# Decoder layer with experts: six of eight blocks of the shared first layer as jobs inside attention, keys and values of cross-attention made once

## The diff under test

Of the eight hidden blocks of the shared first layer, blocks 0 to 5 of batches 0 to 5 become jobs `g1` and `g3` in the attention turns 2 to 7, two turns after the batch's own heads. Their gate is written as tanh, its low part is made on GpSimd, and it is stored to DRAM by SyncE and loaded again for the second layer. The weights of blocks 0 to 5 are split in turn 1. The last two batches, and blocks 6 and 7 of all, stay in the shared stage, which has 120 units instead of 192, 42 of them in the last turn. Keys and values of all eight contexts are made in turn 0, stored to DRAM, and loaded once per batch; the jobs `ctxT`, `k`, `cv` leave the other turns.

```diff
 REST_STEPS = {
-    "ctxT": (0,),
-    "k": (2,),
-    "cv": (3,),
...
+CONTEXT_STEPS = {
+    "ctxT": (1, 2, 3, 4, 5),
+    "k": (8, 9, 11, 12, 14, 15, 17, 18),
+    "cv": (24, 30, 34, 40, 46)}
+
+HIDDEN_STEPS = {
+    "g1": (2, 9, 17, 33, 47, 53),
+    "g3": (4, 13, 18, 36, 50, 58)}
...
+NF = 6
+HIDDEN_LOW_LAG, HIDDEN_STORE_LAG = 3, 5
...
-GROUP_UNITS = 24
-UNITS = B * GROUP_UNITS
-EXPERT_UNIT, POSITIONS_UNIT = 68, 72
+BLOCKS = [tuple(range(NF, FT))] * (B - 2) + [tuple(range(FT))] * 2
+UNIT_TABLE = [(g, i) for g in range(B) for i in range(2 * len(BLOCKS[g]) + 2 * TT)]
+UNITS = len(UNIT_TABLE)
+REST_UNITS = 42
+UNITS_AT = [[u for u in range(REST_UNITS) if u * (H * TT) // REST_UNITS == k] for k in range(H * TT)]
+EXPERT_UNIT, POSITIONS_UNIT = 46, 50
...
 # jobs_of
+            if hidden:
+                for k, job in HIDDEN_JOBS:
+                    steps[k].append(job)
+            if heads and not rest:
+                for k, job in CONTEXT_JOBS:
+                    steps[k].append(job)
...
 # SyncE
+                def load_context(t):
...
+                    for j in range(HG):
...
+                        sp.dma_start(k_diag[rows, :, :, j * S:j * S + S], src).then_inc(k_loaded, 16)
...
+                    sp.dma_start(c_values[:].rearrange("s h a d -> s (h a d)"), src).then_inc(cv_loaded, 16)
+
+                def store_gate(t, j):
+
+                    if j - HIDDEN_STORE_LAG in HIDDEN_STEPS["g3"]:
+                        f = HIDDEN_STEPS["g3"].index(j - HIDDEN_STORE_LAG)
+                        wait_apart(sp, gate_low, t.hidden * NF + f + 2, sp_waits)
...
+                        sp.dma_start(dst, g16[:]).then_inc(gate_stored, 16)
...
 # GpSimd
+                def split_gate(t, f):
+                    pool.wait_ge(gate_high, t.hidden * NF + f + 1)
+                    nc.gpsimd.tensor_tensor(g16[:, 1], gate[:], g16[:, 0], ALU.subtract).then_inc(gate_low, 1)
...
 # ScalarE
+                    elif name == "g1":
+                        act.wait_ge(gate_low, t.hidden * NF + i + 1)
+                        ins = nc.scalar.activation(gate[:], src[:], ACT.Tanh, scale=0.5 / WSCALE)
...
+                    if name == "g3":
                         act.wait_ge(job_done, t.done((name, i)))
+                        act.wait_ge(gate_stored, t.hidden * (NF * 16) + i * 16 + 16)
+                        nc.scalar.activation(g16[:, 0], gate[:], ACT.Copy).then_inc(gate_high, 1)
...
 # VectorE
+                    elif name == "g1":
+                        ins = nc.vector.scalar_tensor_tensor(gate[:], gate[:], 1.0, src[:], ALU.add, ALU.mult)
+                    elif name == "g3":
+                        wait_apart(dve, job_done, t.done(("g1", i)), dve_waits)
+                        ins = nc.vector.scalar_tensor_tensor(gate[:], src[:], 0.5 / (WSCALE * WSCALE), gate[:], ALU.mult, ALU.mult)
...
 # TensorE
+                    elif name in ("g1", "g3"):
+                        w = ("g1", "g3").index(name)
+                        ins = product(out[:], lambda c: ffn.w13[:, i // 2, 0, i % 2, w, c], lambda c: ffn.w13[:, i // 2, 1, i % 2, w, c],
+                                      lambda c: xT[:, 0, c], lambda c: xT[:, 1, c])
```

More of the change, by code:

```diff
@@ L300, in build_attention @@
         qT = sb("qT", [P, 2, NG, T], F16)
-        ctxT = sb("ctxT", [P, 2, KT, S], F16)
-        k_sum = sb("k_sum", [P, NG, S], F32)
+        ctxT = c_probs.rearrange("p a h s -> p (a h s)").bitcast(F16).rearrange("p (h c n) -> p h c n", h=2, c=KT)
+        k_all = sb("k_all", [P, 2, NG, CONTEXTS], F16)
+        cv_place = Placed(field, FIELD["k_all"] * SLOT + 2 * NG * CONTEXTS * 2, 5 * SLOT)
+        cv_rows = [cv_place.take([P, 2, H, VW], F16) for _ in range(3)]
+        gate, g16 = sb("gate", [P, T], F32), sb("g16", [P, 2, T], F16)
         k_diag = sb("k_diag", [P, 2, NG, HG * S], F16)
@@ L414, in turns @@
             n_first, h_first = count_jobs(jobs_of(True, False, True))
[L415 to L419, removed]
+            n_second, h_second = count_jobs(jobs_of(True, True, True))
+            n_full, h_full = count_jobs(jobs_of(True, True, True, True))
+            n_last, h_last = count_jobs(jobs_of(True, True, False, True))
+            n = h = len(START_JOBS)
+            body(Turn(0, 0, True, False, True, n, h))
+            n, h = n + n_first, h + h_first
+            body(Turn(1, 1, True, True, True, n, h))
+            n, h = n + n_second, h + h_second
+            with eng.Fori(0, 2) as i:
                 for k in range(2):
                     done = i * 2 + k
[L422 to L425, removed]
+                    body(Turn(done + 2, k, True, True, True, done * n_full + n, done * h_full + h, hidden=done,
+                              piece=i if k == 0 else None, pieces_before=i + 1 if k == 1 else None))
+            n, h = n + 4 * n_full, h + 4 * h_full
+            body(Turn(6, 0, True, True, True, n, h, hidden=4, piece=2))
+            n, h = n + n_full, h + h_full
+            body(Turn(7, 1, True, True, False, n, h, hidden=5, pieces_before=3))
+            body(Turn(8, 0, False, True, False, n + n_last, h + h_last))
         def count_jobs(jobs):
@@ new lines, in shared_piece, with shared_chunk @@
+                        sp.dma_start(piece_of(ffn.sw_dram, t.piece), piece_split.rearrange("p h n -> p (h n)")).then_inc(piece_stored, 16)
+                def shared_chunk(j):
+                    if j in CHUNK_LOAD_STEPS:
+                        q = CHUNK_LOAD_STEPS.index(j)
+                        if q == 0:
+                            sp.wait_ge(later_low, len(later_raw))
+                        else:
+                            sp.wait_ge(chunk_low, q)
+                        sp.dma_start(chunk_raw, ffn.sw[q]).then_inc(chunk_loaded, 16)
@@ new lines, in first_loads @@
+                def first_loads(t, j):
+                    if j == LATER_LOAD_STEP:
+                        sp.wait_ge(job_ready, t.done(("ctxT", CONTEXT_TILES - 1)))
+                        load_later(["wo", "xwq"])
+                    if j == LAST_LOAD_STEP:
+                        sp.wait_ge(later_low, 1)
+                        load_later(["xwo"])
+                    if j == CONTEXT_STEPS["k"][-1] + CONTEXT_STORE_LAG:
+                        sp.wait_ge(job_done, t.done(("k", 2 * NG - 1)))
+                        sp.dma_start(k_dram, k_all.rearrange("p h m n -> p (h m n)")).then_inc(k_stored, 16)
+                    if j - CONTEXT_STORE_LAG in CONTEXT_STEPS["cv"]:
+                        i = CONTEXT_STEPS["cv"].index(j - CONTEXT_STORE_LAG)
+                        rows, n = context_tile(i)
+                        sp.wait_ge(job_done, t.done(("cv", i)))
+                        sp.dma_start(cv_dram[rows], cv_rows[i % 3][0:n].rearrange("p h a d -> p (h a d)")).then_inc(cv_stored, 16)
@@ new lines, in load_context @@
+                def load_context(t):
+                    if t.rest:
+                        sp.wait_ge(job_ready, t.done(("cy", 2 * TT - 1)))
+                    else:
+                        sp.wait_ge(ones_set, 6)
+                        sp.wait_ge(k_stored, 16)
+                        sp.wait_ge(cv_stored, 16 * CONTEXT_TILES)
+                    for j in range(HG):
+                        rows = slice(j * HD, j * HD + HD)
+                        src = k_v[:, rows]
+                        src = src[t.b] if isinstance(t.b, int) else src[bass.ds(t.b, 1)].rearrange("o p h m s -> (o p) h m s")
+                        sp.dma_start(k_diag[rows, :, :, j * S:j * S + S], src).then_inc(k_loaded, 16)
+                    src = cv_v[t.b] if isinstance(t.b, int) else cv_v[bass.ds(t.b, 1)].rearrange("o s n -> (o s) n")
+                    sp.dma_start(c_values[:].rearrange("s h a d -> s (h a d)"), src).then_inc(cv_loaded, 16)
@@ L498, in body @@
                             transpose_probs(t, j)
-                            if t.rest and t.ahead:
+                            if not t.rest:
+                                first_loads(t, j)
+                            if t.chunks:
+                                shared_chunk(j)
+                            if t.piece is not None:
                                 shared_piece(t, j)
+                            if t.hidden is not None:
+                                store_gate(t, j)
+                            if j == CONTEXT_LOAD_STEP:
+                                load_context(t)
                     else:
                         sp.wait_ge(y_ready, B * H * TT)
-                        sp.wait_ge(piece_stored, 7 * 16)
+                        sp.wait_ge(piece_stored, 3 * 16)
+                        sp.wait_ge(gate_stored, (B - 2) * NF * 16 + 16)
                         ffn.sp_start(sp)
@@ L510, in body @@
                         ffn.sp_load_xT(sp, 1)
-                        for u in range(H * TT):
+                        for u in range(REST_UNITS):
                             ffn.sp_unit(sp, u)
@@ L515, in body @@
```

(86 more changed lines are left out.)

301 lines of the change are left out of this document (178 added, 123 removed).

## The program it belongs to

```python
x = x + attention(layernorm(x))            # causal; scores from a rank-64 latent, one 64x64 matrix per head
x = x + cross(layernorm(x), ctx)           # ctx is (8, 77, 512)
#   K = ctx @ Wk.T + bk;  V = ctx @ Wv.T + bv;  Q = xn @ Wq.T + bq;  softmax(Q K / sqrt(32)) V @ Wo.T + bo
x = x + ffn(layernorm(x))
#   shared = (silu(xf @ sw1) * (xf @ sw3)) @ sw2          # 512 -> 1024 -> 512, every token
#   routed = top 2 of 8 experts by sigmoid(router) + bias, each gelu(xf @ ew1[e]) @ ew2[e], weighted
#   ffn = shared + routed
```

## Where the time went without the edit

| what | before |
|---|---|
| median of 3 runs | 2312.51 us (2308.92 to 2314.02) |
| profiled execution, its own time | 2315.07 us |
| span of that execution | 2313.3 us |
| TensorE matmul busy | 2005.7 us, 87% |
| VectorE, ScalarE, GpSimd busy | 1211.5, 1083.1, 836.5 us |
| mean granted TensorE clock | 0.95 |
| moved by DMA | 245.58 MB |
| first matmul of the shared first layer | at 1283.5 us |
| first product of the routed stage | at 1860.5 us |

### Profiler output for the unedited kernel

The page is one execution under the profiler, slowest core; times in us unless marked ns, Lnnn a source line. Parts: engine busy times, 40 slices in busy tenths (PEclk is TensorE's granted clock), DMA queues, the critical chain, the costliest instruction groups (busy, mean ns, idle before and its releaser), DMA issues. The chain is left out here.

```text
span 2313.3 us, 47788 instructions
## 1 busy us (share of the span) xinstructions
PE 2005.7 (87%) x15882; PEld 1148.0 (50%) x15883; DVE 1211.5 (52%) x2526; ACT 1083.1 (47%) x2094; POOL 836.5 (36%) x906
## 2 busy tenths in 40 slices
PE   4668878868878878878788999999999989999997
PEld 2335555545545545545555545544444445555553
DVE  3546866756757757667668335355432223333332
ACT  2765765756657656657667324223321122222221
POOL 3865334334354344353443110006400034444442
PEclk9789989979989989989899999999999999999999
DMA  6563583564564654644756410195731135454543
GB/s 186 87 121 67 95 178 82 96 145 85 95 150 91 123 112 91 139 100 91 161 141 116 135 55 19 69 156 129 219 132 43 72 87 88 85 90 83 90 84 58
DMA packets 431292, 245.58 MB, mean 106 GB/s; under 512 B 374008, under 2 KB 374008, under 8 KB 426464
## 3 DMA queue, kind: packets, MB, share of 16 engines
q1 hardware_dynamic: 393440, 157.53, 33.8%
q0 software_dynamic: 18176, 37.83, 9.2%
q10 hardware_dynamic: 19456, 47.40, 6.7%
HBM read 95.46 MB, written 63.32 MB: 69 GB/s over the span
## 5 line engine op out<-in xcount | busy, mean ns | idle before, releaser
L558 POOL TENSOR_TENSOR dead<-dead 128x128 f16<-128x128 f32 (+3 forms) x512 | 412.2, 812 | 603.6 <-ACT dead L666 603.6
L664 ACT ACTIVATE dead<-bank,field 128x128 f32<-128x128 f32 (+3 forms) x512 | 270.2, 528 | 174.5 <-DVE field L864 159.3
L666 ACT ACTIVATE dead<-bank,field 128x128 f16<-128x128 f32 (+3 forms) x512 | 271.3, 530 | 0.0
L864 DVE TENSOR_REDUCE field<-bank 128x1 f32<-128x128 f32 (+3 forms) x512 | 241.3, 475 | 44.5 <-PE bank L1042 42.2
L356 DVE SCALAR_TENSOR_TENSOR field<-bank,field 77x512 f16<-77x512 f32 (+2 forms) x272 | 178.8, 679 | 154.4 <-ACT field L600 152.9
L928 PE MATMUL bank<-field 128*128 128x512 f16 (+4 forms) x800 | 224.9, 307 | 31.4 <-DVE field L818 24.5
L929 PE MATMUL bank<-field 128*128 128x512 f16 (+4 forms) x800 | 224.2, 306 | 0.0
L930 PE MATMUL bank<-field 128*128 128x512 f16 (+4 forms) x800 | 224.2, 306 | 0.0
L1690 PE MATMUL bank<-field,dead 128*128 x576 | 219.1, 380 | 2.3 <-DVE dead L1636 1.6
L1691 PE MATMUL bank<-field,dead 128*128 x576 | 219.0, 380 | 0.0
L1692 PE MATMUL bank<-field,dead 128*128 x576 | 218.8, 380 | 0.0
(11 more groups left out here) (195 smaller groups left out, 4489.8 us busy)
## 6 DMA issues: line engine op xcount, KB each, us to landing
field<-in_ew SPq DMA_DIRECT2D x16, 1024.0 KB, 7.5
dead<-dead SPq DMA_TRANSPOSE x512, 3.0
field<-in_x ACTq DMA_DIRECT2D x8, 1024.0 KB, 10.9
x<-field ACTq DMA_DIRECT2D x8, 1024.0 KB, 4.8
xn<-field ACTq DMA_DIRECT2D x8, 1024.0 KB, 6.3
xn_transposed<-field ACTq DMA_DIRECT2D x8, 1024.0 KB, 6.5
dead<-in_x ACTq DMA_DIRECT2D x7, 1024.0 KB, 8.0
field<-x SPq DMA_DIRECT2D x7, 1024.0 KB, 5.6
```

The lines of the kernel that those rows point to most:

```text
L558: nc.gpsimd.tensor_tensor(low_of(probs16, j), probs_of(j), high_of(probs16, j), ALU.subtract).then_inc(probs_low, 1)
L664: nc.scalar.activation(probs_of(k).rearrange("p n t -> p (n t)"), src, ACT.Exp, bias=bias, scale=1.0).then_inc(exp_done, 1)
L666: nc.scalar.activation(high_of(probs16, k).rearrange("p n t -> p (n t)"), src, ACT.Exp, bias=bias, scale=1.0).then_inc(exp_done, 1)
L864: nc.vector.tensor_reduce(neg_max[:, k % STEPS:k % STEPS + 1], score_bank[k % BANKS][:, 0:n], AX_X, ALU.max, negate=True).then_inc(max_don ...
```

## A guess before measuring

TensorE was taken to set the pace, with some 30 us idle per attention turn and none to speak of in the shared stage. -186 + 15 + 90 + 15 - 10 = -76 us, so 2237 us, range 2180 to 2300.

## On the chip

Change in run time: -0.63%.

| what | before | after |
|---|---|---|
| median of 16 runs each | 2311.85 us | 2295.86 us (2290.14 to 2309.68) |
| ratio, with its 95% interval | 1 | 0.9937 (0.9923 to 0.9950) |
| span of the profiled execution | 2313.3 us | 2306.0 us |
| first matmul of the shared first layer in the shared stage | 1283.5 us | 1443.9 us |
| first product of the routed stage | 1860.5 us | 1853.3 us |

The change is faster by 16 us, 0.63%, where 76 us were predicted. So what is said of the steps does not hang on that execution.

A forecast was written before the change was run, and what follows sets the result against it.

The forecast's parts named there:

- The time taken out of the shared stage: Shared stage behind attention: 864 matmuls leave at 0.215 us each, 186 us less, with 15 us given back.
- the allowance of 15: Shared stage: 15 us given back because expert loading, stores, scatters and reloaded gates share a shorter stage.
- The step that failed: Six attention turns: of net 27 us added, 12 fall into idle time and higher clock; 15 remain, 90 in all.
- The guess of 12: Attention turns: about 12 us of added work per turn absorbed by idle time and a higher clock.
- its strongest way to be slower: Attention turns: nothing filled, serial gate chain stalls 15 us more each; 252 us, about 2400 us total; slower: chance 0.09.
- The likely case: Whole kernel: 76 us less, 2237 us, with 15 us more in each of six attention turns.
- The 30 us of idle time in a turn: Attention turns: TensorE idle some 30 us each, in many short waits for bank copies and transposed probabilities.
- A higher clock: Attention turns: part of the 12 us absorbed per turn comes from a clock above the granted 0.92.
- Turn 0, with all keys and values: First attention turn: making all keys and values there costs some 15 us.
- Two turns without new blocks: Two attention turns that receive no moved blocks gain about 10 us together.
- The time named for idle time wholly filled: Whole kernel: near 2170 us if TensorE's idle time in attention were filled wholly.

The follow-up runs named there:

- the second execution: The changed kernel run once more, unaltered, for a second profile: 2300.3 us (one run), profiled span 2298.5 us.

## Looking back

### Why the prediction was right in direction and wrong in size

**The main cause.** Moving 36 blocks of the shared first layer into attention gained nothing: it took 161 to 163 us from the end of the kernel and put 168 to 173 us into attention, in the two executions that were profiled. With only the other half of the change, keys and values made once, the kernel takes 2295.5 us; with both halves it takes 2295.9 us. The 16 us that were measured are those of the keys and values. The blocks' matmuls did fill some of TensorE's idle time, 9.6 us a turn, and the waits that came with them gave back 9.5.

**The time taken out of the shared stage was nearly right.** 171 us were predicted (864 matmuls of 0.215 us, less 15 us for waits); the stretch from the first shared product to the first routed one went from 577.0 to 409.4 us, 167.6 less. From the first shared product to the end of the kernel it is 167.7, and 7.1 of these came with the keys and values alone, which no longer stand in the last turn; the blocks alone took 161 to 163 us there, 8 to 10 less than predicted. TensorE's idle time in the stretch grew from 12 to 27 us, the size of the allowance of 15, though that was given for crowded transfers. No run tested what those waits are. The trace puts 4.7 us of them down to VectorE, which makes the gates' low parts, and 7.9 us to jobs of the last turn; 5.4 us stand ahead of the first product of the second layer without a releaser in the trace, and end 6.7 us after SyncE issued the load of the stored gates, so that one may be a transfer.

**The step that failed: 12 of 27 us per turn would fall into idle time, leaving 15 us a turn and 90 us in all.** Turns 2 to 6 grew by 26.5 us each and turn 7 by 17.3, 150 us together (144 in the second execution). This one term is 54 to 60 us off, and the whole prediction 60 (76 predicted, 16 measured). What it had at nothing is the price of the new waits. It hid two terms of nearly equal size:

- Filling. Against turns of 158.4 us with no moved block, the 12 products, at 2.59 us each, are 31 us of work. When their matmuls were kept but the passes over the gate were cut to 16 columns and the wait for its store was gone, turns took 179.9 us: 21.5 more, so about 9.6 us fell into idle time and into a higher clock (TensorE idle for 23.1 us a turn instead of 30.5, granted clock 0.95 instead of 0.91). The guess of 12 was fair for this term.
- New waits. With the whole gate chain (ScalarE, VectorE and GpSimd passes over 512 columns and the wait for the store), turns took 189.4 us, 9.5 more. The largest piece is one step, 20: ScalarE, working through its jobs in order, stood 5.1 us for the store of the gate before it could write the next one into the same tile; SyncE had issued that store 7.9 us after the gate was complete, behind transposes of probabilities. (An estimate from these rows: issued at once, with the 2.6 us that such a store took to land, it would have been down at 386.3 us, before ScalarE came to it at 389.0.) The copies behind it came late, TensorE stood 2.8 us and then ran part of the stretch at 1.2 GHz (granted clock 0.84), and the step took 10.7 us in place of 6.0 in each of five turns. With the product that waited moved six steps later the step was back at 6.0 us and the kernel at 2283.5 us.

So the prediction named the gate chain, but only in its strongest way to be slower, as 15 us more a turn on top of no filling at all. The likely case had no price for it, and 9.5 us was the price. The turn adds up so: 31.1 us of products (34 predicted, at a clock of 0.92), less 4.5 for keys and values (7 predicted), less 9.6 filled (12 predicted), plus 9.5 of new waits (nothing predicted), 26.5 in place of 15.

**Idle time is a matter of place.** The 30 us of idle time in a turn were read as one store that any work could draw on, made of many short waits for bank copies. The largest row of waits in the kernel before is neither short nor a bank copy: from 600 to 1200 us TensorE stood eight times, 4.0 us on average, for the tiles that ScalarE normalises in a layernorm (its line L644), at two places in a turn. Steps 13 to 16, one of the two, lasted 11.1, 11.3 and 11.2 us with none, one and two products put there, since they end in that wait; at step 33 the product cost 2.59 us, its full price. At steps 17 and 18 the first placement had two more that cost 4.9 us together, and at steps 36 and 37 one cost 4.5, more than its price. At steps 9 and 47 a part came back in the step behind: 1.9 and 1.6 us for one product. The same products at other steps, with no instruction less, took 178.8 us a turn and 2254.0 us in all, a gain of 58 us over before. Of the 10.6 us a turn that this gave over the first placement, 4.6 are step 20, where the wait for the store is gone; the other 6.0 lie at other steps and at the seams of turns (where two executions of one kernel also differed by 1 us), although two of the new steps, 22 and 34, cost the full 2.6 us as well. The run changed all steps at once, so what each of them gave is read from the trace and was not tested alone.

**My own first explanation was wrong too.** I held that the moved matmuls simply cost their full price. With only three of every twelve left and all else kept, the kernel should then have become 139 us shorter; it became 38 shorter (one run). Idle time rose from 29 to 39 us a turn and the mean clock fell from 0.93 to 0.89, as the waits the matmuls had covered came into the open. That the price of the products and the growth of a turn by them agreed so well, 31.1 and 31.0 us, was the filling and the new waits cancelling.

**A higher clock was expected in attention, and came only in part.** The mean over turns 2 to 6 was 0.92 before, 0.91 with keys and values alone, 0.93 with the blocks as well, 0.95 without the work and waits of the gate chain and 0.96 with the products at other steps. TensorE had a lower clock where it stood: in turn 4, steps 13 to 16 ran at 0.77 with 5 us of idle time in them, and at 1.00 when two products filled them. The Trainium skill, "TensorE: Matmul & The Clock Gate", in the section "What's actually happening", names two states of the array's clock, 1.2 GHz when it is idle and 2.4 GHz when it is busy. The traces here agree: the granted clock has two levels, half and full, and a wait and the low level come together.

**The small terms.** Turn 0, with all keys and values, grew by 11.7 us (15 predicted). Two turns without new blocks were to gain 10 us together: turn 1 gained 1.2 us, perhaps since the weights of the moved blocks are split there (not tested), and with keys and values alone the last turn and all behind it gained 7.1 us. A turn gained 4.5 us by them, where 7 were expected. The time named for idle time wholly filled, near 2170 us, does not follow from the sum, which gives 2147 with nothing left of the 90. **The forecast range**, from 2180 us to 2300 us, did contain 2295.9 us; the size of the gain was off by a factor of nearly five.

The Trainium skill, "Perfetto Trace Analysis", section "Optimization Strategy", says that interleaving regimes with different contended engines may help. The runs agree, with a condition: interleaving gained nothing as first placed, 2295.9 against 2295.5 us without it, and 42 us when most products were placed by the gaps, 2254.0 us.

### What to carry to other kernels

Before counting on idle time, list it by step, with what ends each wait: in this kernel work was free only directly ahead of a wait that ended at a fixed time, and at a step without idle time it cost what it had cost before. Price the moved work's dependent passes as well as its matmuls; an in-order engine that waits for a store before it reuses one tile delays everything behind it, and here one such wait took back 4.7 us a turn, half of what was filled. Look, too, where the store stands in the program of the engine that issues it. And when a change has two halves, time each alone: here one half carried the whole gain.

### What the runs showed of the hardware

- Matmuls taken out can lower the clock that the rest runs at: 108 matmuls, 23 us, less in a turn brought only 8.5 us, since idle time rose from 29.2 to 39.3 us and the mean granted clock was 0.89 in place of 0.93 (one run).
- A store of 256 KB landed 2.6 us after its issue (median of 36), and yet ScalarE waited 5.1 us for it. The time went before the issue: the gate was complete at 383.7 us, and its store was issued at 391.6 us, behind six transposes of probabilities in SyncE's program.
- After TensorE had stood for 2.8 us at step 20 of turn 2, the matmuls of 512 columns behind the wait followed each other at 0.43 us instead of 0.215, at the half level of the granted clock, and later at 0.215 again.
